# Four attention blocks and three MLPs in one program: the fourth attention's mask, bias and opening order, the rows kept between the third attention and its MLP, and the order of the MLP heads

## The edit

In L3's attention the mask becomes an add of VectorE from the scores' bank into `probs`, which also frees the bank; maximum and subtraction then work in SBUF. The output bias is added to x by GpSimd, ahead of the outputs. The turns of the first element's rows come ahead of the projection of the keys, and VectorE takes the keys out where ScalarE did. L2's attention keeps its last element's rows in SBUF, and L2's MLP begins with that element; the three others are still loaded, one of them into the second weight's raw buffer, whose load comes later. In all three MLP heads the moments of the second element come ahead of the first's split, ScalarE copies out the second element before it takes the roots of the third and fourth, and two blocks of the second element's products come ahead of the third's turns. In the first group of either L0 attention, three of four copies of the third element's turned rows come behind the first exponential, and VectorE splits the map before it takes two elements' moments.

```diff
@@ -740,9 +740,11 @@
                     roots(a, 3)
                 take_bias(G)
                 if first:
-                    for k in range(KT):
+                    take_norm(a, 2, 0)
+                exps(G, 0)
+                if first:
+                    for k in range(1, KT):
                         take_norm(a, 2, k)
-                exps(G, 0)
                 take_turned(G, 0)
                 exps(G, 1)
                 take_turned(G, 1)
@@ -894,12 +896,10 @@
                 if first:
                     scale_rows(a, 0)
                     scale_rows(a, 1)
+                take_map(G, range(8))
+                if first:
                     moments(a, 2)
-                    take_map(G, range(4))
                     moments(a, 3)
-                    take_map(G, range(4, 8))
-                else:
-                    take_map(G, range(8))
...
@@ -1188,10 +1187,10 @@
                 b = g // GROUPS
                 if g + 2 < ALL:
                     load_stack(g + 2)
-                if g % GROUPS == GROUPS - 1:
+                if g % GROUPS == GROUPS - 1 and b + 1 < B:
                     sp.wait_ge(s["out_added"], TPB * (b + 1))
                     sp.dma_start(n.dram["l2_rows"][:, b * TPB:(b + 1) * TPB, :], rows[:, :, :]).then_inc(s["rows_stored"], 16)
-            sp.wait_ge(s["rows_stored"], 16 * B)
+            sp.wait_ge(s["rows_stored"], 16 * (B - 1))
...
+            pool.wait_ge(s["bo_loaded"], 16)
+            for b in range(B):
+                pool.wait_ge(s["rows_ready"], b + 1)
+                for t in range(TPB):
+                    here = n.x[:, b * TPB + t, :]
+                    pool.tensor_tensor(here, here, bo_row[:, :], ALU.add).then_inc(s["bias_added"], 1)
...
             def logits(b, t):
                 i = b * TPB + t
-                if i == 0:
-                    pe.wait_ge(s["mask_ready"], 1)
                 if t == 0:
                     use = ("query", b, GROUPS - 1)
                     pe.wait_ge(work_free[WORK[use] % 2], work_uses(use))
                 if i >= 2:
-                    pe.wait_ge(s["shifted"], i - 1)
-                for half in range(2):
-                    pe.matmul(score[:, i % 2, half * 512:(half + 1) * 512].rearrange("p (h c) -> p h c", c=C), pick[0:1, :],
-                              mask[:, b * C:(b + 1) * C].unsqueeze(1).to_broadcast([1, 512 // C, C]), start=True, stop=False)
-                    for m in (2 * half, 2 * half + 1):
-                        last = pe.matmul(score[:, i % 2, m * 4 * C:(m + 1) * 4 * C], queries[:, b % 2, m, t * P:(t + 1) * P],
-                                         keys[:, m, b, :, :].rearrange("p h c -> p (h c)"), start=False, stop=m % 2 == 1)
+                    pe.wait_ge(s["logits_read"], i - 1)
+                if i == 0:
+                    use = ("key", GROUPS - 1)
+                    pe.wait_ge(work_free[WORK[use] % 2], work_uses(use))
+                for m in range(GROUPS):
+                    last = pe.matmul(score[:, i % 2, m * 4 * C:(m + 1) * 4 * C], queries[:, b % 2, m, t * P:(t + 1) * P],
+                                     keys[:, m, b, :, :].rearrange("p h c -> p (h c)"), start=True, stop=True)
                 last.then_inc(s["logits_done"], 1)
...
                 out = work_bank(("out", b, t))
-                pe.matmul(out, pick[:, :], bo_parts[:, :], start=True, stop=False)
                 for m in range(GROUPS):
                     last = product3(pe, out, (mixed_hi[:, m, t * P:(t + 1) * P], mixed_lo[:, m, t * P:(t + 1) * P]),
-                                    (wo_hi[:, m, :], wo_lo[:, m, :]), False, m == GROUPS - 1)
+                                    (wo_hi[:, m, :], wo_lo[:, m, :]), m == 0, m == GROUPS - 1)
                 last.then_inc(s["work_done"], 1)
 
-            project_keys(0)
-            project_keys(1)
             turn_norm(0, 0)
             turn_norm(0, 1)
+            project_keys(0)
+            turn_norm(0, 2)
+            project_keys(1)
+            turn_norm(0, 3)
             project_keys(2)
-            turn_norm(0, 2)
             project_keys(3)
-            turn_norm(0, 3)
...
             act.wait_ge(s["wq_loaded"], 16)
             for k in range(KT):
                 act.copy(wq_hi[:, k, :], wq_raw[:, k, :]).then_inc(s["wq_high"], 1)
-            take_keys(0)
-            take_keys(1)
-            take_norm(0, 0)
-            take_norm(0, 1)
-            take_keys(2)
-            take_norm(0, 2)
-            take_keys(3)
-            take_norm(0, 3)
+            for k in range(KT):
+                take_norm(0, k)
...
-            def constants():
+            def take_mask():
                 dve.wait_ge(s["keep_loaded"], 16)
-                link(dve.tensor_scalar(pick[:, :], n.ident[0:LOW + 1, :], 0.0, None, ALU.mult))
-                link(dve.tensor_scalar(pick[0:1, :], n.ident[0:1, :], 0.0, 1.0, ALU.mult, ALU.add), False)
-                link(dve.tensor_scalar(pick[LOW:LOW + 1, :], n.ident[LOW:LOW + 1, :], 0.0, 1.0, ALU.mult, ALU.add))
                 dve.tensor_scalar(mask[:, :], keep[:, :], 0.0, -1e30, ALU.is_equal, ALU.mult).then_inc(s["mask_ready"], 1)
-                dve.wait_ge(s["bo_loaded"], 16)
-                link(dve.tensor_copy(bo_parts[:, :], bo_raw[:, :]))
-                dve.tensor_tensor(bo_parts[LOW:LOW + 1, :], bo_raw[LOW:LOW + 1, :], bo_parts[LOW:LOW + 1, :].bitcast(F32), ALU.subtract)\
-                    .then_inc(s["bias_ready"], 1)
+
+            def take_keys(m):
+                use = ("key", m)
+                if m == 0:
+                    dve.wait_ge(s["keys_zeroed"], 1)
+                dve.wait_ge(s["work_done"], WORK[use] + 1)
+                for j in range(4):
+                    mine = slice(32 * j, 32 * j + 32)
+                    last = dve.tensor_scalar(keys[mine, m, :, j, :], work[mine, WORK[use] % 2, 0:CTOK].rearrange("p (b c) -> p b c", b=B),
+                                             n.col("l3_bk", m)[mine, :], None, ALU.add)
+                last.then_inc(work_free[WORK[use] % 2], 1)
...
                 dve.wait_ge(s["logits_done"], i + 1)
-                scores = score[:, i % 2, :].rearrange("p (h c) -> p h c", h=H)
-                link(dve.tensor_reduce(top[:, t % 2, :], scores, AX.X, ALU.max))
-                dve.tensor_tensor(probs[:, b % 2, t, :, :], scores, top[:, t % 2, :].unsqueeze(2).to_broadcast([P, H, C]),
+                mine = probs[:, b % 2, t, :, :]
+                if i == 0:
+                    dve.wait_ge(s["mask_ready"], 1)
+                dve.tensor_tensor(mine, score[:, i % 2, :].rearrange("p (h c) -> p h c", h=H),
+                                  mask[:, b * C:(b + 1) * C].unsqueeze(1).to_broadcast([P, H, C]), ALU.add).then_inc(s["logits_read"], 1)
+                dve.wait_ge(s["logits_read"], i + 1)
+                link(dve.tensor_reduce(top[:, t % 2, :], mine, AX.X, ALU.max))
+                dve.tensor_tensor(mine, mine, top[:, t % 2, :].unsqueeze(2).to_broadcast([P, H, C]),
                                   ALU.subtract).then_inc(s["shifted"], 1)
...
             def add_out(b, t):
                 use = ("out", b, t)
+                dve.wait_ge(s["bias_added"], b * TPB + t + 1)
                 dve.wait_ge(s["work_done"], WORK[use] + 1)
                 dve.tensor_tensor(n.x[:, b * TPB + t, :], work[:, WORK[use] % 2, :], n.x[:, b * TPB + t, :], ALU.add)\
                     .then_inc(work_free[WORK[use] % 2], 1)
 
             moments(0)
             scale_rows(0)
-            constants()
+            take_mask()
+            lows(0, 0)
+            take_keys(0)
+            lows(0, 1)
+            lows(0, 2)
+            take_keys(1)
+            lows(0, 3)
+            take_keys(2)
+            take_keys(3)
             moments(1)
-            for k in range(KT):
-                lows(0, k)
             moments(2)
             moments(3)
             scale_rows(1)
...
-        rows = n.sbuf(f"{tag}_rows", [P, 2, TPB, D], F32, mem)
+        rows = (kept if kept is not None else n.sbuf(f"{tag}_rows0", [P, TPB, D], F32, mem), n.sbuf(f"{tag}_rows1", [P, TPB, D], F32, mem))
...
+        def element(c):
+
+            return (c + B - 1) % B if src_dram is not None else c
...
-            def load_rows(c):
-                sp.dma_start(rows[:, c % 2, :, :], src_dram[:, c * TPB:(c + 1) * TPB, :]).then_inc(rows_loaded[c], 16)
-
+            def load_rows(c, buffer):
+                e = element(c)
+                sp.dma_start(buffer, src_dram[:, e * TPB:(e + 1) * TPB, :]).then_inc(rows_loaded[c], 16)
+
+            sp.dma_start(raw1[:, :, :], n.block(first, 0)).then_inc(raw1_loaded, 16)
             if src_dram is not None:
-                load_rows(0)
-                load_rows(1)
-            sp.dma_start(raw1[:, :, :], n.block(first, 0)).then_inc(raw1_loaded, 16)
-            sp.dma_start(raw2[:, :, :], n.block(second, 0)).then_inc(raw2_loaded, 16)
```

(111 more changed lines are left out.)

## What the kernel has to compute

```python
x = L0(x, ctx, ctx)      # two attentions with layer norms, then an MLP with gelu
x = L1(x, ctx)           # x + alpha * attention, one head of 512
x = L2(ctx, x, mask)     # queries from x, keys from ctx and x; rms norm; MLP
x = L3(x, ctx, mask)     # below

def L3(x, ctx, mask):
    h = layer_norm(x, ln1_w, ln1_b)
    q, k, v = heads(h @ q_w + q_b), heads(ctx @ k_w + k_b), heads(ctx @ v_w + v_b)
    scores = where(mask, q @ k.T / sqrt(32), lowest)
    hidden = merge(softmax(scores) @ v) @ cproj_w + cproj_b + x
    y = gelu(layer_norm(hidden, ln2_w, ln2_b) @ fc_w + fc_b) @ proj_w + proj_b
    return hidden + y
```

## Baseline

| what | before |
|---|---|
| time, median of 3 runs | 2911.71 us |
| the profiled execution's own time | 2905.99 us |
| its span in the profile | 2904.2 us |
| busy: TensorE, VectorE, ScalarE, GpSimd | 93%, 49%, 27%, 12% |
| mean granted TensorE clock | 0.965 |
| pitch of 512-column product matmuls in L3's MLP at full clock | 0.23 us |
| L3's MLP, from the first moments to the end of the wait for the third element's rows | 2520.37 to 2555.08 us |
| granted clock, 2520 to 2545 us, 2545 to 2560 us, 2560 to 2600 us | 0.73, 0.77, 1.00 |

### Its profile

The page is one execution under the profiler, slowest core; times in us unless marked ns, Lnnn a source line. Parts: engine busy times, 40 slices in busy tenths (PEclk is TensorE's granted clock), DMA queues, the critical chain, the costliest instruction groups (busy, mean ns, idle before and its releaser), DMA issues. The chain is left out here.

```text
span 2904.2 us, 30355 instructions
## 1 busy us (share of the span) xinstructions
PE 2707.2 (93%) x12360; PEld 1955.0 (67%) x12360; DVE 1417.9 (49%) x2247; ACT 794.8 (27%) x1379; POOL 361.6 (12%) x230
## 2 busy tenths in 40 slices
PE   7999998999799999889999999859999799799999
PEld 6787777777588887545444444348888656578887
DVE  4556555555763443235345454364343475564442
ACT  4313232223221112115343443331111333231110
POOL 0000000000120000014243434222000200120000
PEclk9999999999899999989999999879999899899999
DMA  4011110110100002021112121030000100100001
GB/s 183 30 45 43 59 58 22 38 57 1 62 15 15 30 0 82 35 54 47 47 52 57 44 64 41 21 134 29 15 15 1 63 1 1 55 8 29 30 0 58
DMA packets 35282, 119.10 MB, mean 41 GB/s; under 512 B 7842, under 2 KB 7971, under 8 KB 25416
## 3 DMA queue, kind: packets, MB, share of 16 engines
q1 hardware_dynamic: 35144, 117.17, 12.1%
HBM read 82.00 MB, written 8.39 MB: 31 GB/s over the span
## 5 line engine op out<-in xcount | busy, mean ns | idle before, releaser
L1485 ACT ACTIVATE l_weighed<-l_across 128x512 f32<-128x512 f32 (+1 forms) x320 | 183.2, 595 | 298.6 <-PE l_across L1368 295.0
L1535 DVE TENSOR_REDUCE l_top<-l_slot 128x1 f32<-128x512 f32 x256 | 170.3, 678 | 192.7 <-PE l_slot L1346 191.9
L546 PE MATMUL l_wide<-l_key_map,l_norm 128*128 128x260 f32 x1024 | 237.6, 385 | 2.7 <-ACT l_norm L701 2.3
L546 PEld LDWEIGHTS l_wide<-l_key_map,l_norm 128*128 128x128 f32 x1024 | 193.6, 192 | 32.8 <-ACT l_norm L701 2.7
L1368 PE MATMUL l_across<-l_q_stack,l_k_stack 99*128 99x512 f32 (+1 forms) x320 | 185.9, 586 | 12.3 <-ACT l_weighed L1485 9.1
L1216 POOL TENSOR_TENSOR l_paired<-l_weighed 128x2048 f32<-128x2048 f32 x32 | 145.5, 4548 | 397.1 <-ACT l_weighed L1485 338.3
L880 DVE TENSOR_TENSOR x<-l_added,x 128x512 f32<-128x512 f32 x128 | 87.2, 687 | 82.0 <-PE l_added L131 62.0
L1346 PE MATMUL l_slot<-l_k_stack,l_q_stack 97*128 97x512 f32 x256 | 111.7, 437 | 16.6 <-DMA l_k_stack<-l_k_parts 8.2
L1368 PEld LDWEIGHTS l_across<-l_q_stack,l_k_stack 99*128 99x128 f32 (+1 forms) x320 | 58.5, 184 | 96.9 <-issue 61.0
L129 PE MATMUL l_added<-l_value_map_hi,l_probs_T_hi 128*128 128x512 f32 x256 | 112.5, 439 | 6.4 <-DVE x L880 2.4
L2264 ACT ACTIVATE l2m_hidden<-l2m_up,columns 128x512 f32<-128x512 f32 x64 | 44.2, 692 | 270.4 <-PE l2m_up L131 268.9
(11 more groups left out here) (376 smaller groups left out, 5967.6 us busy)
## 6 DMA issues: line engine op xcount, KB each, us to landing
l_k_stack<-l_k_parts SPq DMA_DIRECT2D x192, 72.0 KB, 2.0
l_q_stack<-l_q_parts SPq DMA_DIRECT2D x192, 64.0 KB, 2.0
l_wk<-in_weights SPq DMA_DIRECT2D x9, 1024.0 KB, 4.8
l_wv<-in_weights SPq DMA_DIRECT2D x9, 1024.0 KB, 4.8
l_wo<-in_weights SPq DMA_DIRECT2D x9, 1024.0 KB, 4.8
l_wqT<-in_weights SPq DMA_DIRECT2D x8, 1024.0 KB
l0m_raw<-in_weights SPq DMA_DIRECT2D x8, 1024.0 KB, 4.7
l2m_raw<-in_weights SPq DMA_DIRECT2D x8, 1024.0 KB, 5.9
```

What stands on the lines that cost most here:

```text
L546: last = pe.matmul(wide[:, j, 0:W], norm[:, k, at:at + P], key_map[:, k, b, :, :].rearrange("p h c -> p (h c)"), start=k == 0, stop=k == K ...
L1485: act.activation(weighed[0:height(c), (CHUNKS * g + c) % RING, j, :], across[0:height(c), use % 2, :], ACT.Exp)\
L1535: dve.tensor_reduce(top[:, t, j:j + 1], slot[:, i % 2, :], AX.X, ALU.max, negate=True).then_inc(s["top_ready"], 1)
```

## On the chip

The kernel now needs 1.7% less time.

The changed kernel took 2859.22 us (median of 4 runs, 2856.35 to 2864.27) against 2911.59 us before: a ratio of 0.9827, 95% interval 0.9814 to 0.9839. Ratios and intervals here are the record's estimates and can differ a little from the quotient of the two medians, which is 0.9820 for this pair. The profiled execution of after took 2859.50 us.

The account below looks back on a forecast made before the run. TensorE, 93% busy, was taken to bound the kernel almost everywhere. Terms of 20, 9, 14 and 5 us summed to 48, counted as 44 because some waits would only move: 2868 us, range 2850 to 2888.

Parts of the forecast that it names:

- First block: First block's attentions: two first groups get their exponential earlier, cutting TensorE's 13.8 us wait for probabilities; 5 us gained.
- MLP heads: Starts of the three MLPs: second element's products ahead of the third's turns cover most waits; 6, 6 and 8 us, 20 together.
- Kept rows: Second MLP's first turn: without last store and first load, its 18.0 us wait falls to the third's 8.8; 9 us.
- Fourth attention: 48 mask and bias matmuls leave TensorE, 11 us; VectorE's added passes lose about 2; earlier opening 5; together 14 us.
- the opening: Fourth attention's start: row turns cover the 9.9 us key-weight wait, keys and constants leave the chain; 5 us.
- The way to the other side: GpSimd's adds hold VectorE 20 us, mask passes delay fourth attention 20 us, head waits only move: 2940 us; slower 0.03.

## Looking back

### Why the prediction was right, and where its terms were wrong

The main cause, stated outright: the change gained 52.4 us (2911.59 to 2859.22 us) because TensorE stood idle less in the first block and in the MLP heads and had less work in the fourth attention, and these gains do not depend on one another. The two traces account for 46.5 us: the first block's order gave 17.8, most of it from an exponential taken earlier; the MLP heads and the kept rows gave 17.5; the fourth attention gave 13.0; a stage that the change leaves alone took 1.9 more. The other 5.9 us are the draw of the executions: the profiled one of the kernel before was 5.6 us below its median, that of the changed kernel 0.3 above. Each part alone on the kernel before was faster, 2888.50, 2890.01 and 2893.77 us against 2907.77 us, which is 51.0 us in sum.

The forecast added 20 us for the heads, 9 for the kept rows, 14 for the fourth attention and 5 for the first block to 48 us, and took 44 because some waits would only move. That the total came out well is in part luck: the first block brought 12.8 us more and the heads 10.1 us less than forecast, and inside the fourth attention two errors cancelled as well.

**First block: predicted 5 us, measured 17.8. This step failed by its size.** The prediction read the row "13.8 us in nine waits, the longest 6.1" as one long wait, of which a part would go. The longest stood twice, 6.07 us in the first group of either attention, and the two made up 12.1 of the 13.8. In each ScalarE's first exponential stood behind four copies of turned rows, three of which waited 1.4 us each for TensorE's next turns, so it started 7.9 us after the first copy ended; now it starts 1.3 us after. With the earlier exponential alone the kernel took 2896.56 us and the first block was 14.5 us shorter: both gaps gone, and the granted clock at 1.00 where it had been 0.72 around each gap. The map's order, which the prediction did not price, gave the other 3 us: TensorE had waited 1.7 us for the map's low part in both groups and 1.2 us once more.

**MLP heads: predicted 20 us, measured 9.9. This step failed too, by half.** The prediction took the waits between the turns (8.4 us in the third MLP, 11.8 in the second) as time that products placed ahead would mostly cover. In the third MLP the 8.4 us for rows became 1.5 us for rows and 4.9 us for low parts and hidden rows, and the head was 2.4 us shorter; the first MLP's was 3.5. In the second the order alone brought 4.0 us (65.4 us before, 61.3 with the new order and all rows loaded). So most of the waits moved to the next step of one chain, in which VectorE and ScalarE prepare rows for TensorE. In the three traces with this order the first head took 48.6 to 49.8 us and the third 48.4 to 50.2, so either gain is uncertain by more than 1 us.

**Kept rows: predicted 9 us, right in size, and only in part for the reason given.** The changed kernel without them took 2867.57 us instead of 2859.22, 8.4 us more, and the second MLP's head was 7.5 us longer in the trace. The prediction let the second MLP's first wait (18.0 us) fall to the third's (8.8). It was 17.9 us without the kept rows and 13.3 with them, so about half of the gain came there, and the rest where later rows had waited for their loads. What kept the first wait long is GpSimd's split of the first weight, which held VectorE's row scaling beside it: with the split moved behind the scaling, the wait was 7.4 us.

**Fourth attention: predicted 14 us, measured 13.0, and alone 12.5. The size is right by luck.** The prediction priced the 48 mask and bias matmuls at the 0.23 us pitch of other matmuls, 11 us, and let VectorE's 16 added passes lie beside TensorE but for 2 us at the end. The passes took 1.22 us each, as estimated. But the mask matmuls' own pitch was 0.42 us and the bias matmuls' 0.43 in the kernel before, about 20 us for the 48. Over the stage TensorE's busy time fell by 28.1 us (211.53 to 183.45 us), while its idle time rose by 15.1 us (26.9 to 42.0); the difference is the 13.0. Of that rise 7.5 us are waits for VectorE's low parts and probabilities (4.9 us before, 12.4 after); that they come from its added passes is the likely reading, but no run added the passes alone. Up to the first output added the gain was 3 us, where the opening was to give 5: TensorE's wait of 9.9 us for the key weights went, but it now waits 7.6 us for the turned rows, 9.7 instead of 4.9 for low parts and 6.7 for queries. The last comes because ScalarE takes three roots ahead of the queries, whose moments VectorE reaches only after the keys that it was given.

**The way to the other side** was that GpSimd's 16 additions of the output bias hold VectorE up for some 20 us. They held it for about 2 us: two of the 16 normalising multiplies met an addition and took 2.25 and 2.26 us instead of 1.22, and half of the additions ran while VectorE took moments or stood idle. GpSimd's weight splits, which the kernel before has too, do hold VectorE in the MLP heads; with them moved behind the row scaling, that scaling fell from 7.59 to 1.68 us and the kernel took 2858.27 us, not told apart from 2859.22.

**What stays open:** what sets the length of an MLP head after the change. No run took the chain of row moments, copies and low parts apart, and none moved the later split in the second MLP, beside which VectorE needs 7.0 us for two pieces of hidden rows that take 1.1 us elsewhere, just ahead of the end of a TensorE wait of 6.4 us. Nor did a run part the 28.1 us of TensorE's busy time by mask, bias and their neighbours.

### What to carry to other kernels

When a waits view says "nine times, longest 6.1", ask how often the longest occurs before pricing it, and look on the timeline at what the releasing engine itself waited for: here ScalarE's exponential stood in program order behind three copies that waited for TensorE, so TensorE in the end waited for itself. Waits between the steps of one preparation chain were not a sum to be had here; those of different stages were. Price a matmul at its own pitch on the timeline, not at that of another kind (0.42 us against 0.23 here), and expect part of the work that leaves one engine to come back as its waiting for another: 28.1 us less busy were 13.0 us less time. A total that comes out right says little of its terms, and running each part alone tells them apart.

### What the runs showed of the hardware

One GpSimd instruction can hold VectorE for nearly its whole length. Of the four row scalings at the second MLP's start, two ran in 0.49 and 0.48 us, the third met GpSimd's cast of 1.89 us and took 2.16, and the fourth met the subtract of 4.55 us:

```profile
1876.71 4.71 DVE L2324 TENSOR_SCALAR l_rows<-l_rows,l2m_inverse 128x512 f32<-128x512 f32 x1
```

It ended at 1881.42 us, 0.3 us after the subtract (1881.13). With the split out of the way all four took 1.68 us. The Trainium skill, page "SBUF — State Buffer", section "SBUF: two separate sides", calls the port pair of the two engines an "exclusive lock", held for the whole instruction, and names VectorE's two-port modes and two inputs from SBUF as what needs it; the trace agrees with the lock, and no run here shows which of the two the row scaling has. GpSimd waits in its turn: beside the normalising multiply of 2.25 us in the fourth attention one of its additions took 2.25 us instead of 1.29.

An instruction with one input from PSUM was not held, as VectorE in the kernel without the kept rows shows, then GpSimd:

```profile
1893.98 2.47 DVE L2327 TENSOR_TENSOR l2m_norm_lo<-l2m_up,l2m_norm_hi 128x512 fp32r<-128x512 f32 x4
...
1896.57 3.38 DVE L2317 TENSOR_SCALAR l2m_rows<-l2m_rows,l2m_inverse 128x512 f32<-128x512 f32 x4
```

```profile
1893.93 4.55 POOL L2172 TENSOR_TENSOR l2m_w2l<-l2m_raw,l2m_w2h 128x2048 fp32r<-128x2048 f32 x1
```

The low parts read PSUM and ran beside the split at their usual 2.47 us; the scaling behind them reads SBUF and lost 1.7 us until the split ended. The row statistics, which read one input from SBUF, were not held either: four took 2.46 us beside the split before this one, as they do without one.

L1 and L2's attention, whose work up to the last addition neither the change nor an experiment touched, took 744.9 to 752.7 us in the eight traces, while the body of each MLP agreed within 0.06 us. So a single trace's span can't weigh a term of 5 us here; the stretch that the term acts in can.
